# A two-layer graph network on one core: the second layer norm cut into pieces and taken ahead of the typed products, more buffers for it, and the bias row added by GpSimd

### Which function is being tuned?

```
h = relu(layernorm(x))                                  # first norm
a1 = S h ; a2 = S a1                                    # S: sum over edges with 1/sqrt(deg) weights
x = x + (h + a1 + a2) / 3                               # "residual", input of the second layer
h = relu(layernorm(x))                                  # second norm
h_all[t] = h @ W[t], t = 0..15                          # typed products, W[t] = sum_b alpha[t,b] weight[b]
m = weighted mean over edges of h_all[type, end node], by source node
out = x + layernorm(m) * gamma + beta + bias + h @ w_self
```

### What does the change do?

The second norm of a group no longer stands in one piece. VectorE's `second_norm(g, part)` has parts 0, 1, 2 and 4 (3, 5 and 6 hold nothing); in the loop, part `b % 7` of group `g + 2` stands ahead of block `b`'s copies. Part 0 does what GpSimd's `scaled` and VectorE's addition did, as seven instructions of one block each. ScalarE normalises one block for each block of the loop, seven blocks ahead, and takes the root of group `g + 2` at the fourth block of group `g`. There are seven buffers `x1` (before: three) and five buffers `xin` (before: two), four of them in the gather ring, whose column of ones GpSimd restores after the last load has been used. The load of group 0 is issued ahead of the second gather stage, those of groups 1 to 6 at the start of the typed stage, and that of group `g + 7` at the fifth block of group `g`. The store of a group's sums is issued behind the typed store of the following group's first block. The product with the row of ones is gone; GpSimd adds the row to the whole group of `x1` once ScalarE has normalised it (signal `biased`, for which VectorE waits at a group's first self sum). GpSimd and VectorE no longer wait at the stage's end until the sums are stored; SP does.

```diff
-        x1 = [walk[...] for k in range(3)]
-        scl = [walk[...] for k in (3, 4)]
-        xin = [walk[...] for k in (5, 6)]
+        SUMS, AHEAD = 7, 5
+        x1 = [walk[...] for k in range(SUMS)]
+        xin = [work[:, 8 * GW:9 * GW]] + [rings[:, k * GW:(k + 1) * GW] for k in range(AHEAD - 1)]
...
@@ SP
+            def res_in(g):
+                after(sp, res1_ready, g - AHEAD + 1)
+                sp.dma_start(xin[g % AHEAD], rows_of(xres[0], g)).then_inc(res0_loaded[g % AHEAD], 16)
...
+                    res_in(0)          # ahead of relay(1), the second gather stage
                 relay(p)
             sp.wait_ge(step_summed[1], STEPS)
-            sp.wait_ge(y_added[1], STEPS)
-            res_in(0)
-            res_in(1)
+            for g in range(1, AHEAD):
+                res_in(g)
             for b in range(N_BLOCKS):
                 g = b // GB
-                if b % GB == 0 and g + 2 < GROUPS:
-                    res_in(g + 2)
+                if b % GB == 4 and g + AHEAD + 2 < GROUPS:
+                    res_in(g + AHEAD + 2)
+                if b in (0, 2):
+                    res_in(AHEAD + b // 2)
...
-                if b % GB == GB - 1:
-                    sp.wait_ge(self_added, b + 1)
-                    sp.dma_start(rows_of(xres[1], g), x1[g % 3]).then_inc(sums_stored[g % 3], 16)
+                if b % GB == 0 and g:
+                    sums_out(g - 1)
@@ GpSimd
             for g in range(GROUPS):
-                if g + 2 < GROUPS:
-                    scaled(g + 2)
+                pool.wait_ge(h_written[1], GB * (g + 1))
+                pool.tensor_tensor(x1[g % SUMS], x1[g % SUMS], rows[:, 1, :]..., ALU.add).then_inc(biased, 1)
                 pool.wait_ge(ht_made, GB * g + GB)
                 pool.memset(y_group(g), 0.0).then_inc(y_zeroed, 1)
+            pool.wait_ge(res1_ready, GROUPS)
+            pool.memset(ring3[:, :, D:HW], 1.0).then_inc(ones_set, 1)
             for k in range(3):
                 pool.wait_ge(typed_stored[k], 16 * ((N_BLOCKS - k + 2) // 3))
-                pool.wait_ge(sums_stored[k], 16 * ((GROUPS - k + 2) // 3))
@@ TensorE
-                pe.wait_ge(h_written[1], b // GB + 1)
+                pe.wait_ge(h_written[1], b + 1)
...
-                pe.matmul(bank[6 + b % 2][:, 0:D], h_tr[:, b % 2, :], wself, start=True, stop=False)
-                pe.matmul(bank[6 + b % 2][:, 0:D], ones_sq[0:1, :], rows[0:1, 1, :], start=False, stop=True) \
+                pe.matmul(bank[6 + b % 2][:, 0:D], h_tr[:, b % 2, :], wself, start=True, stop=True) \
@@ ScalarE
+            def block_normalised(b):
+                g, i = b // GB, b % GB
+                if i == 0:
+                    act.wait_ge(scales_ready[1], g + 1)
+                act.activation(y_group(g)[:, i, 0:D], x1[g % SUMS][:, i, :], ACT.Relu, ...).then_inc(h_written[1], 1)
...
             for b in range(N_BLOCKS):
-                if b % GB == 0 and g < GROUPS:
-                    roots(1, g)
-                    normalised(1, g, x1[g % 3])
                 if b + 1 < N_BLOCKS:
                     turned(b + 1)
+                if b + GB < N_BLOCKS:
+                    block_normalised(b + GB)
+                if b % GB == 3 and g + 2 < GROUPS:
+                    roots(1, g + 2)
@@ VectorE
+            def second_norm(g, part):
+                v = x1[g % SUMS]
+                if part == 0:
+                    dve.wait_ge(res0_loaded[g % AHEAD], 16 * (g // AHEAD + 1))
...
+                    for i in range(GB):
+                        t = dve.scalar_tensor_tensor(v[:, i, :], y_group(g)[:, i, 0:D],
+                                                     dinv3[:, g * GB + i:g * GB + i + 1], xin[g % AHEAD][:, i, :],
+                                                     ALU.mult, ALU.add)
+                    link(t)
+                    dve.sem_inc(res1_ready, 1)
+                elif part == 1:
+                    after(dve, h_written[1], GB * (g - 1))
+                    statistics(1, g, v, D)
+                elif part == 2:
+                    variances(1, g)
+                elif part == 4:
+                    scales(1, g)
...
-                if b % GB == 0 and g + 2 < GROUPS:
-                    second_norm(g + 2)
+                if g + 2 < GROUPS:
+                    second_norm(g + 2, b % GB)
```

More of the change, by code:

```diff
@@ L286, in build @@
         bank = [c.enter_context(nc.psum_tensor(f"bank{k}", [P, 512], F32)) for k in range(8)]
-        load = [sem(f"load{k}") for k in range(10)]
+        load, small_loaded = [sem(f"load{k}") for k in range(5)], sem("small_loaded")
         iotas_made, zero_made, consts_ready, edges_ready = sems("iotas_made zero_made consts_ready edges_ready")
@@ L447, in _ @@
                     sp.dma_start(wb, weight.rearrange("b i o -> i b o")).then_inc(load[4], 16)
+                    for k in range(2):
+                        sp.wait_ge(res0_stored[k], 16 * (GROUPS // 2))
+                    res_in(0)
                 else:
@@ L709, in _ @@
             pe.wait_ge(span_done, span_number(1, FULL, L_SPANS))
-            pe.wait_ge(load[6], 16)
+            pe.wait_ge(small_loaded, 80)
             transposed(0)
@@ L810, in turned @@
                 act.copy(h_tr[:, b % 2, :], bank[b % 2][:, 0:P]).then_inc(ht_copied, 1)
-            for g in range(2):
-                roots(1, g)
-                normalised(1, g, x1[g])
-            turned(0)
+            def block_normalised(b):
+                g, i = b // GB, b % GB
+                if i == 0:
+                    act.wait_ge(scales_ready[1], g + 1)
+                act.activation(y_group(g)[:, i, 0:D], x1[g % SUMS][:, i, :], ACT.Relu, bias=nmr[:, g % 2, i:i + 1],
+                               scale=rstd[:, g % 2, i:i + 1]).then_inc(h_written[1], 1)
+            roots(1, 0)
+            for i in range(GB):
+                block_normalised(i)
+                if i == 0:
+                    turned(0)
+            roots(1, 1)
             for b in range(N_BLOCKS):
-                g = b // GB + 2
-                if b % GB == 0 and g < GROUPS:
-                    roots(1, g)
-                    normalised(1, g, x1[g % 3])
+                g = b // GB
                 if b + 1 < N_BLOCKS:
                     turned(b + 1)
+                if b + GB < N_BLOCKS:
+                    block_normalised(b + GB)
+                if b % GB == 3 and g + 2 < GROUPS:
+                    roots(1, g + 2)
                 after(act, typed_stored[b % 3], 16 * (b // 3))
@@ L1030, in _ @@
             table(0, dinv)
-            for k in range(3):
-                dve.wait_ge(load[7 + k], 16)
+            dve.wait_ge(small_loaded, 80)
             link(dve.tensor_tensor(rows[:, 1, :], rows[:, 1, :], rows[:, 2, :], ALU.add))
@@ L1222, in _ @@
                     table(1, dinv2)
[L1225 to L1237, removed]
+            def second_norm(g, part):
+                v = x1[g % SUMS]
+                if part == 0:
+                    dve.wait_ge(res0_loaded[g % AHEAD], 16 * (g // AHEAD + 1))
+                    if g >= SUMS:
+                        dve.wait_ge(sums_stored[(g - SUMS) % 3], 16 * ((g - SUMS) // 3 + 1))
+                    for i in range(GB):
+                        t = dve.scalar_tensor_tensor(v[:, i, :], y_group(g)[:, i, 0:D],
[10 more added lines that the diff above has]
+                    scales(1, g)
+            for g in range(2):
+                for part in range(GB):
+                    second_norm(g, part)
             for b in range(N_BLOCKS):
                 g = b // GB
-                if b % GB == 0 and g + 2 < GROUPS:
-                    second_norm(g + 2)
+                if g + 2 < GROUPS:
+                    second_norm(g + 2, b % GB)
                 after(dve, typed_stored[b % 3], 16 * (b // 3))
```

44 lines of the change are left out of this document (19 added, 25 removed).

### What does the profiler show before the change?

How to read it: one execution, slowest core, us unless ns; L and a number is a source line. 1 busy time by engine, 2 the same in 40 slices (tenths; PEclk the granted TensorE clock), 3 DMA queues, 4 the chain that set the end, 5 groups by cost and what they waited for, 6 DMA issues and landing times.

```text
span 12706.0 us, 189468 instructions
## 1 busy us (share of the span) xinstructions
PE 8327.4 (66%) x23405; PEld 5577.5 (44%) x23405; DVE 7489.3 (59%) x27232; ACT 1034.2 (8%) x2740; POOL 9048.7 (71%) x9537
## 2 busy tenths in 40 slices
PE   2666666666666566666666666677666666666665
PEld 1444444444444344444444444334444444444444
DVE  6666666676666666667555444334555555555557
ACT  2111111111111111111000000121000000000001
POOL 5777777777777677777777777304777777777775
PEclk6555555555555555555555555686555555555555
DMA  3222222222222222222222222343222222222222
GB/s 119 53 54 53 53 53 54 54 53 54 54 54 54 70 54 53 53 53 54 53 53 54 53 54 53 117 189 120 53 53 54 54 53 53 53 54 54 53 53 73
DMA packets 423757, 796.54 MB, mean 63 GB/s; under 512 B 155225, under 2 KB 257231, under 8 KB 409567
## 3 DMA queue, kind: packets, MB, share of 16 engines
q0 software_dynamic: 303136, 621.43, 18.7%
q1 hardware_dynamic: 119446, 162.99, 3.6%
q10 hardware_dynamic: 30, 0.01, 0.0%
HBM read 648.93 MB, written 134.86 MB: 62 GB/s over the span
## 4 chain that ended last, share of the span: by engine, by line
POOL 62%; issue 22%; DMA 9%; PE 3%; SPq 1%; DVE 1%; ACT 0%; DVEq 0%; POOLq 0%; ACTq 0%
POOL rings L543 42%; POOL rings L571 20%; DMA rings<-gather_table,walk 5%; DMA rings<-typed_rows,base 3%; PE bank L719 3%; SPq L434 1%; DMA walk<-residual 1%; ACT base L749 0%; POOL walk L528 0%; DMA work<-in_edge_type 0%; SPq L437 0%; PE bank L724 0%; DVE work L1024 0%; DVE bns L957 0%; POOL work L578 0%
## 5 line engine op out<-in xcount | busy, mean ns | idle before, releaser
L679 PE MATMUL bank<-rings,O 128*128 x20496 | 7589.9, 487 | 3918.7 <-SPq L429 3655.5
L679 PEld LDWEIGHTS bank<-rings,O 128*128 128x128 f32 x20496 | 5057.9, 310 | 6428.9 <-issue 6406.1
L543 POOL DMA_INDIRECT rings<-gather_table,walk x6250 | 5908.7, 945 | 1941.0 <-issue 1769.2
L571 POOL DMA_INDIRECT rings<-typed_rows,base x3125 | 2952.6, 945 | 965.8 <-issue 869.6
L1207 DVE TENSOR_TENSOR base<-base,bank 128x128 f32 x6444 | 1857.4, 288 | 2886.2 <-PE bank L679 2748.2
L1267 DVE TENSOR_TENSOR base<-base,bank 128x129 f32 x3804 | 1101.6, 290 | 1790.3 <-PE bank L679 1686.5
L1198 DVE TENSOR_SCALAR O<-iota_f,walk 128x128 f32<-128x128 f32 x6444 | 1864.5, 289 | 4.7
L1256 DVE TENSOR_SCALAR O<-iota_f,tabs 128x128 f32<-128x128 f32 x3804 | 1335.8, 351 | 8.7 <-DMA residual<-walk 5.4
L797 ACT COPY bank<-base 128x256 f32<-128x256 f32 (+1 forms) x921 | 333.3, 362 | 4839.9 <-DVE base L1079 4237.0
L741 ACT ACTIVATE rstd<-rstd 128x7 f32<-128x7 f32 x42 | 8.8, 209 | 6251.8 <-DVEq L1284 3960.8
L719 PE MATMUL bank<-work 128*128 128x512 f32 x784 | 382.3, 633 | 128.5 <-ACT work L826 79.4
(11 more groups left out here) (181 smaller groups left out, 1782.8 us busy)
## 6 DMA issues: line engine op xcount, KB each, us to landing
rings<-gather_table,walk POOLq DMA_INDIRECT x6250, 2.5
typed_rows<-work SPq DMA_DIRECT2D x66, 1024.0 KB, 3.8
rings<-typed_rows,base POOLq DMA_INDIRECT x3125, 2.5
typed_rows<-base SPq DMA_DIRECT2D x32, 1024.0 KB, 3.9
gather_table<-work SPq DMA_DIRECT2D x28, 448.0 KB, 5.4
residual<-work SPq DMA_DIRECT2D x14, 448.0 KB, 5.3
walk<-residual SPq DMA_DIRECT2D x14, 448.0 KB, 6.9
residual<-walk SPq DMA_DIRECT2D x14, 448.0 KB, 5.9
```

The lines of the kernel that those rows point to most:

```text
L543: pool.indirect_dma_start(ring3[:, n % SLOTS, 0:D], None, tabs_d[p], rows_at(src_t[:, n:n + 1])) \
L571: pool.indirect_dma_start(ring3[:, n % SLOTS, 0:D], None, typed_d, rows_at(idx_s[:, col:col + 1])) \
L679: pe.matmul(bank[s % banks][:, 0:width], O[:, s % banks, :], rings[:, bass.ds(slot * HW, width)], start=True, stop=True).then_inc(step_sum ...
```

### What were the times without the change?

| | |
|---|---|
| median of three runs | 12704.49 us (12703.63 to 12706.15) |
| the profiled execution | 12707.78 us, its span 12706.0 us |
| mean granted TensorE clock | 0.527 of full speed |
| GpSimd busy | 9048.7 us (71%) |
| TensorE busy | 8327.4 us (66%) |
| VectorE busy | 7489.3 us (59%) |
| typed stage, first typed product to last copy | 8106.5 to 8686.8 us |

### What was predicted before the run?

In the typed stage TensorE was taken as the limit inside groups, and load and norm waits at boundaries. 153.4 + 40.2 + 8.2 + 1.8 - 2 = 201.6 us saved gave 12503 us, range 12488 to 12550.

### Faster or slower?

The kernel now needs 1.7% less time.

The changed kernel takes 12488.67 us, median of four runs (12488.13 to 12489.75); before, run beside it, 12705.32. The ratio is 0.983, 95% interval 0.9813 to 0.9847: 216.6 us, or 1.7%, faster. The prediction was 12503, range 12488 to 12550. The profiled execution took 12488.2 us with a span of 12486.4, so 219.6 us of span are to be accounted for.

A forecast was written before the change was run, and what follows sets the result against it.

The forecast's parts named there:

- start, last sum to first product: Typed stage's start: without the load wait and two whole norms, the first product comes at 8098.3, saving 8.2 us.
- small costs: VectorE's 84 further instructions, the ring's column of ones and the load ahead of the second gather stage: 2 us lost.
- Boundary stalls: First blocks of groups 1 to 11: TensorE's waits for load and norm, and the half-speed block after, go; 153.4 us.
- The row of ones: Product removed from TensorE's chain in each of 98 blocks: 0.41 us each, 40.2 us saved.
- The rival by which the row was nearly free: In each block the transpose's weight load, hidden behind the row's product, comes out in its place: 12522 us; chance 0.07.
- VectorE: Norm parts ahead of each block's copies: part 0 takes 2.0 us, first copy 1.1 us late at most, hidden.
- The rival of pacing evictions: VectorE's parts or ScalarE's order hold a bank in two blocks of a group: 12527 to 12557 us; chance 0.13.
- the sentence on slack: VectorE's first copy of a block can be late by 2.4 us before the next product into that bank waits.
- GpSimd's addition: One addition of the row a group replaces the product: 2.07 us, like the same shape in the last stage.
- The rival's mechanism: GpSimd's addition and VectorE's part 0 block each other, 2.07 us in each of 14 meetings: 12532 us; chance 0.03.
- the slower case: Short gaps in every block keep TensorE at clock 0.50, 7.14 us a block instead of 3.92: 12819 us; chance 0.03.
- the case of no effect: Load or norm still ends last at each boundary; only bias and start gain, 48 us: 12656 us; chance 0.03.

The follow-up runs named there:

- the two half experiments: The changed kernel with the norm in one piece again, 12584.1 us; and with group g + 2's load again issued at group g's first block, 12572.8 us.
- dve_4: The changed kernel with four further 128 x 128 two-operand VectorE instructions ahead of each block's copies, results unused; 12508.6 us.
- add_later: The changed kernel with GpSimd's first addition of the row waiting until group 1's scales are done; 12487.0 us.
- dve_7: The changed kernel with seven further 128 x 128 two-operand VectorE instructions ahead of each block's copies, results unused; 12537.6 us.
- few_buffers: The changed kernel with four sum buffers instead of seven and two residual-load buffers instead of five, loads ten blocks ahead; 12485.8 us.
- norm_whole: The changed kernel with early loads, but group g + 2's second norm in one piece at group g's first block; 12584.1 us.

### Why was the prediction right, and where it was off?

The stages before and after moved by 1.5 us together. The rest of the 219.6 lies in the typed stage, from the last sum of the gathers to the first typed gather (602.8 us before, 384.7 after):

| term | predicted | measured | how |
|---|---|---|---|
| start, last sum to first product | 8.2 | 8.8 | 16.06 before, 7.30 after |
| first product to last block's | 153.4 + 40.2 = 193.6 | 207.5 | 575.89 before, 368.40 after |
| end, last block to first gather | 1.8 | 1.9 | 10.84 before, 8.96 after |
| small costs | -2 | none placed | |

In spans the sum was short by 219.6 - 201.6 = 18.0 us: 13.9 in the middle, 2 for the small costs, 0.6 at the start and the end, 1.5 outside of the stage. The measured time is below the forecast's 12492 and 0.7 us inside the range. The range's low end was there for the row at its busy time and a better start and end, not for what happened, so that it held is in part luck.

*Boundary stalls*: right in mechanism and size. No load and no normalisation stand in the chain past the start, and the two half experiments show the two waits that it named. That the first half-speed block after each gap belongs to the stall is borne out too: the clock is 1.00 through 356 us. (It cost 2.2 to 2.7 us a stall; 2.7 was the last boundary's.)

*The row of ones*: right in mechanism, mis-sized by 14 us or so, most of the 18. The step was "I take 0.41, since the four terms of the chain close on the block's period". The terms close, but one of them, the transpose's 0.26, was no property of the transpose: 0.15 of it was weight loading that the product in front left uncovered. The row was worth 0.566 a block (97 of them 54.9 us; with 153.4 that is 208.3 against the 207.5 measured). The upper bound, its busy time of 0.48, wasn't one either, since a cost in the successor stands in no row of the instruction itself. The rival by which the row was nearly free, because the transpose's load would come out in its place, had it the wrong way round: it was the row that brought it out.

*VectorE*: part 0 took 1.93 where 2.0 was assumed, and no eviction paces TensorE past block 1. The wait of 0.67 us in block 1, where TensorE was to run without a break, follows L976 beside GpSimd's addition in VectorE's chain. The rival of pacing evictions did not come, but dve_4 shows it nearer than the sentence on slack said: 1.2 us more a block, with a meeting of the two engines once a group, were enough.

*GpSimd's addition*: 2.08 us each, as its twin. The rival's mechanism is real, as add_later, dve_4 and dve_7 show; it did not decide, because past the start the two miss each other, as worked out: the addition from 8149.94 ends at 8152.02, part 0 starts at 8153.44, and of part 0's 98 instructions the longest took 0.353 us. The Trainium skill's page "SBUF — State Buffer", section "Who interferes with whom", says that such pairs take turns, and add_later agrees for the two-operand instruction (3.76 against 1.93). For an instruction such as L976 it says that a tensor-scalar form can enter a mode that needs the shared ports; 1.75 against 0.17 beside the addition agrees with that, though no run here shows the mode.

*The other rivals*: the clock never fell after block 1, and the load was never late, so neither the slower case nor the case of no effect had anything to start from.

### What carries over to other kernels?

When a chain closes on a period, ask of each term whether it is the instruction's own or its neighbour's: removing an odd instruction from a regular run can give back more than its own time, and the cheapest test is to give it the regular shape (here the identity and 128 rows: 33 of the 53 us without any other engine's help). A boundary stall made of two waits in a row needs both moved; with one half alone 58 or 69 of the 153 us of stalls went, while few_buffers' two buffers for loads and four for sums did as well as five and seven. Slack is a stock over neighbouring blocks, not an allowance for each.

### What did the runs show of the hardware that was not expected?

- A product whose weights have 1 or 64 rows, between products with 128, costs 0.566 us a block in all, where one with 128 rows costs 0.22: its own weights and its successor's don't load under the product before. One row and 64 rows cost the same (12541.3 and 12540.7 us).
- A VectorE instruction on 128 x 7 elements with one SBUF tensor as input took 1.75 us instead of 0.17 beside a GpSimd addition, and ended 0.04 us after it. Seven on 128 x 128 with two SBUF operands took 3.76 (add_later) and 3.80 (dve_7) instead of 1.93 and 1.92, four took 3.02 instead of 1.14 (dve_4). The profile shows all of this as busy time of VectorE.
- After gaps of 5.5 us in norm_whole (one of 8.0; twelve with 68.2 us in all) TensorE came back at a granted clock of 0.50, and its first eight products took 5.4 to 5.7 us instead of 3.44. In dve_7 the clock fell to 0.50 behind one wait of 2.63 us in block 1, soon after the half-speed first block (six products took 4.54 us). Its later waits, three in neighbouring blocks of each group and 1.42 us at most, left it at 1.00.
